# Edge weights of the second graph layer held in a PSUM bank for the product with the gathered rows

**Profile.** How to read it: one execution, slowest core, us unless ns; L and a number is a source line. 1 busy time by engine, 2 the same in 40 slices (tenths; PEclk the granted TensorE clock), 3 DMA queues, 4 the chain that set the end, 5 groups by cost and what they waited for, 6 DMA issues and landing times.

```text
span 1765.1 us, 20638 instructions
## 1 busy us (share of the span) xinstructions
PE 1235.6 (70%) x6342; PEld 1023.8 (58%) x6342; DVE 1126.1 (64%) x1759; ACT 607.8 (34%) x1199; POOL 941.0 (53%) x905
## 2 busy tenths in 40 slices
PE   5799999558999999999999999943333333333333
PEld 4688888547878787878787888732222222222221
DVE  4733446378777777777777778426666666666663
ACT  3222222314454545454545454522222121222221
POOL 1042000277565655555555564037777777777773
PEclk9899999869999999999999999975555555556555
DMA  6354446567676767777777776343333333333332
GB/s 145 121 145 135 132 133 226 179 181 216 209 233 214 235 213 227 221 229 219 224 228 221 233 211 220 85 122 105 107 105 105 107 106 107 106 108 105 106 109 58
DMA packets 103849, 286.53 MB, mean 162 GB/s; under 512 B 20805, under 2 KB 40409, under 8 KB 100661
## 3 DMA queue, kind: packets, MB, share of 16 engines
q0 software_dynamic: 56032, 169.34, 32.1%
q1 hardware_dynamic: 47774, 116.71, 21.8%
HBM read 189.33 MB, written 96.65 MB: 162 GB/s over the span
## 4 chain that ended last, share of the span: by engine, by line
PE 49%; POOL 26%; issue 12%; DMA 5%; DVE 5%; ACT 1%; SPq 1%; DVEq 0%; ACTq 0%; POOLq 0%
POOL kv L680 25%; PE banks L866 12%; PE banks L894 11%; PE banks L824 5%; PE banks L758 5%; PE banks L842 4%; DMA kv_table<-tstage 3%; PE banks L812 3%; PE banks L780 2%; PE banks L766 2%; PE banks L786 1%; POOL kv L666 1%; PE banks L834 1%; PE banks L858 1%; DMA x_all<-in_x 1%
## 5 line engine op out<-in xcount | busy, mean ns | idle before, releaser
L666 POOL DMA_INDIRECT kv<-kv_table,rows x416 | 457.9, 1101 | 295.9 <-PE banks L894 126.2
L680 POOL DMA_INDIRECT kv<-message_table,rows x416 | 445.8, 1072 | 202.2 <-issue 126.4
L983 PE MATMUL banks<-wr_r,onehot_r 128*121 128x512 f32 x416 | 193.3, 641 | 395.6 <-DVE wr_r L1585 395.6
L983 PEld LDWEIGHTS banks<-wr_r,onehot_r 128*121 128x121 f32 x416 | 125.0, 316 | 463.6 <-DVE wr_r L1585 313.0
L866 PE MATMUL banks<-wr_r,x1T_r 128*121 128x512 f32 x1248 | 323.2, 402 | 2.2 <-ACT mstage L1128 2.2
L1219 ACT ACTIVATE wr_r<-banks 128x1024 fp32r<-128x1024 f32 x104 | 106.4, 1023 | 416.6 <-DVE banks L1593 416.6
L866 PEld LDWEIGHTS banks<-wr_r,x1T_r 128*121 128x121 f32 x1248 | 216.7, 183 | 51.4 <-ACT mstage L1128 3.3
L1128 ACT ACTIVATE mstage<-banks,gate 121x256 f32<-121x256 f32 x416 | 171.1, 471 | 152.2 <-PE banks L866 134.5
L894 PE MATMUL banks<-kv,onehot_r 128*121 128x264 f32 x832 | 202.9, 393 | 0.0
L1593 DVE TENSOR_TENSOR banks<-kv,norms 128x1024 f32<-128x1024 f32 x104 | 128.0, 1230 | 91.4 <-DMA kv<-message_table,rows 91.4
L1585 DVE TENSOR_TENSOR wr_r<-banks,wr_r 128x1024 fp32r<-128x1024 f32 x104 | 127.2, 1223 | 86.1 <-ACT wr_r L1219 86.1
(11 more groups left out here) (141 smaller groups left out, 1490.5 us busy)
## 6 DMA issues: line engine op xcount, KB each, us to landing
message_table<-mstage SPq DMA_DIRECT2D x104, 484.0 KB
kv_table<-tstage SPq DMA_DIRECT2D x26, 1210.0 KB
kv<-kv_table,rows POOLq DMA_INDIRECT x416, 5.4
kv<-message_table,rows POOLq DMA_INDIRECT x416, 2.8
query_table<-qstage_r SPq DMA_DIRECT2D x26, 242.0 KB
qb_r<-query_table SPq DMA_DIRECT2D x26, 242.0 KB
kv<-in_Wr POOLq DMA_DIRECT2D x2, 2048.0 KB, 14.3
xb<-in_x SPq DMA_DIRECT2D x26, 121.0 KB
```

The costliest lines, as they stand in the source:

```text
L666: pool.indirect_dma_start(kv[:, n % 2, u, 0:2 * C], None, ktab, bass.IndirectOffsetOnAxis(ap=rows[:, 0, n, u:u + 1], axis=0)).then_inc(kv_ ...
L680: pool.indirect_dma_start(mrows[:, r.q, u, :], None, mtab, bass.IndirectOffsetOnAxis(ap=rows[:, 1, r.number, u:u + 1], axis=0)).then_inc(l ...
L983: last = mm(b_l[r.q][:NODES, 0:2 * C], onehot_r[:, r.par, u, :], rows_r[:, r.par, u, :, :].rearrange("p k c -> p (k c)"), start=(u == 0), ...
```

**Starting point.**

| | us |
|---|---|
| median of 3 runs | 1767.35 |
| lowest, highest | 1766.09, 1767.82 |
| the profiled execution: its own time | 1766.86 |
| its span, first to last instruction | 1765.1 |
| second layer in it: first copy to PSUM | 1162.56 |
| last gather issued (end) | 1742.08 |

**Reference program.**

```python
def _L1_gnn_ref(h, norm, weight, gate_weight, src, dst, rel_type):
    all_msg = jnp.einsum('nf,rfo->rno', h, weight)
    msg = all_msg[rel_type, src] * norm
    all_gate = jnp.einsum('nf,rf->rn', h, gate_weight[..., 0])
    gate = jax.nn.sigmoid(all_gate[rel_type, src])[:, None]
    msg = msg * gate
    agg = jax.ops.segment_sum(msg, dst, num_segments=n_nodes)
    return jax.nn.relu(agg)
...
x = _layernorm(x + _L0_gnn_ref(x, ..., src, dst, edge_type_5, node_type_3), axis=-1)
x = _layernorm(x + _L1_gnn_ref(x, edge_weight1, ..., src, dst, edge_type_16), axis=-1)
```

**Modification.**

`norms` is copied once, at the start of the second layer, into PSUM bank 3 as `b_norms` [128, 26, 16] (416 of the bank's 512 floats), and `weigh_rows` reads its weights there instead of in SBUF. DVE waits for this copy too before it goes on. Nothing else is altered; the arithmetic is the same.

```diff
         b_iota = bank[2][:, 0:NODES]
+        b_norms = bank[3][:, 0:ROUNDS * U].rearrange("p (j u) -> p j u", j=ROUNDS)
...
-                w = norms[:, bass.ds(r.number, 1), u].rearrange("p j u -> p (j u)").unsqueeze(2).broadcast_to([P, GU, C])
+                w = b_norms[:, bass.ds(r.number, 1), u].rearrange("p j u -> p (j u)").unsqueeze(2).broadcast_to([P, GU, C])
                 v.tensor_tensor(b_weighed[g % 2], mrows[:, r.q, u, :], w, ALU.mult).then_inc(l_weighed, 1)
...
             v.tensor_copy(b_iota, iota_n[:, :]).then_inc(const_ready, 1)
-            dve.wait_ge(const_ready, 2)
+            v.tensor_copy(b_norms, norms[:, :, :]).then_inc(const_ready, 1)
+            dve.wait_ge(const_ready, 3)
             mark(Turn(dve, 0, 2))
```

**Effect.** Change in run time: -2.5%.

The changed kernel takes 1725.19 us (median of 4 runs, 1720.44 to 1726.29) against 1767.59 for the kernel before (median of 4): a ratio of 0.9752, with a 95% interval of 0.9729 to 0.9776. 1726.7 had been predicted.

What follows compares the result with a forecast made beforehand. POOL's gathers bound the kernel; after the change a loop of 20.66 us, less 0.1, would. With 24 rounds of 20.56 and a last of 18.6, 40.6 us are saved: 1767.35 - 40.6 = 1726.7 us, range 1713 to 1736.

Steps and rivals of the forecast that it cites:

- POOL is the bound: Second layer of the kernel before: it lasts as long as 416 gathers, one behind the other.
- stretching: 98 gathers lie across a product's end and take longer than the usual 946 ns, 52.3 us in all.
- That all 416 gathers would be free: After the change, every second-layer gather on POOL was to take 0.94 to 0.96 us.
- The copy into PSUM: Added DVE copy, 128 x 416: 0.6 us, covered by DVE's 11.39 us idle before the first rows land.
- The product's price: DVE's product with one source moved to PSUM: costs 0 more, give or take 0.01 us.
- The rival with two uses of PSUM: Product reading and writing PSUM at once takes longer; at twice the time per element 1812 us; chance of slower 0.04.
- The 62 cycles more: Fixed cost of a PSUM source per product, 0.065 us, 4.9 us over the layer; left out of the sum.
- a loop of 20.66 us: Round through DVE, ACT, PE and finish, longer than POOL's 20.0 us, bounds the changed kernel; chance 0.76.
- a forecast from POOL alone: Rival that POOL stays the bound, loop 20.0 us or less: layer ends 52.3 us sooner, 1715.0 us; chance 0.13.
- The clock: PE's second eight matmuls partly run at full clock: 0.1 us a round on average, bounds 0 and 0.66.
- The last round: Final second-layer round, without a one-hot matrix (2.1 us less) and without the 0.1 us gain: 18.6 us.

Runs made afterwards that it cites:

- e7: Changed kernel with the 0 to 120 for the second layer's one-hot matrix read from SBUF instead of PSUM: 1754.49 us.
- e5: Kernel before with one more DVE instruction in finish, a copy of 242 elements from PSUM that nobody reads: 1751.56 us, ratio 0.9900.
- e9: Changed kernel with two copies of 242 elements from PSUM, which nobody reads, in front of the one-hot matrix: 1737.86 us.
- e4: Changed kernel with PE's second-layer matmuls over the high part alone, 256 columns instead of 512: 1717.41 us.
- e2: Changed kernel with DVE's finish moved behind the product of group 1 and ACT's deviation behind the high part of group 1: 1719.14 us.
- e11: Changed kernel with finish moved behind the product of group 1, measured again in five rounds: 1716.15 us, ratio 0.9704 to the kernel before.
- e10: Changed kernel with finish moved behind the product of group 1, plus two unread copies in front of the one-hot matrix: 1715.47 us.
- e1: The changed kernel run again unaltered, three rounds: 1725.97 us, ratio 0.9757 to the kernel before.
- e12: The changed kernel run again unaltered, five rounds: 1727.86 us, ratio 0.9773 to the kernel before.
- e3: Changed kernel with one unread copy of 242 elements from PSUM in finish, between the statistics and their aggregation: 1724.29 us.
- e6: Kernel before with finish moved behind the product of group 1, the weights still in SBUF: 1744.87 us.
- e8: Changed kernel with the weights of groups 0 and 3 read from SBUF as before, groups 1 and 2 from PSUM: 1732.55 us.

**Why the prediction was right, step by step.**

- **POOL is the bound; 52.3 us of it is stretching under products with two SBUF sources.** Right: 445.8 to 393.5 us. e7 and e5 show the mechanism on its own, once on another instruction, once with the product only shifted. That all 416 gathers would be free was not quite so: two small instructions of `finish` can hold one too (0.15 us in this profile, up to 1.0 in the others, see e7).
- **The copy into PSUM costs 0.6 us, hidden.** Right: 0.58 us at 1159.18, and DVE then still waits 10.85 us for the first rows.
- **The product's price is unchanged.** Right, and 11 ns to the good side (1219 against 1230). Part of the 11 is position: a product behind a wait takes longer than one straight behind other work, and 54 of 104 waited before, 6 after. Like with like (medians) it is 1234 against 1229 ns and 1223 against 1218. The rival with two uses of PSUM needed 0.47 us more and falls. The 62 cycles more for a PSUM source, from the Trainium skill's page "VectorE: DVE Perf Modes" (section "⚠️ The TRN2 errata — SBUF-src ops pay a fixed extra latency per instruction"), aren't seen in this duration either. The one-hot matrix of the second layer takes 2165 ns in the mean with `iota_n` in SBUF (e7) and 2164 with `b_iota` in PSUM.
- **POOL's gain is not all had, a loop of 20.66 us takes over.** Right, and the step that mattered: a forecast from POOL alone gave 1715.0. The usual rounds are 20.53 to 20.74, 20.63 in the mean. e9 shows that the loop binds, e4 that PE is in it, e2, e11 and e10 that without `finish` in it POOL's 20.0 is left.
- **The clock gives 0.1 us a round.** About right in the mean, with some luck, since 0.1 was a choice between 0 and 0.66, and not right in the form. The 24 rounds average 20.51 (20.56 forecast). Most gain nothing, and four of 24 come to 19.87 to 19.98. One of the four, as windows (PE, PEld, DVE, ACT, POOL busy, granted clock, DMA, GB/s):

```profile
1390.00:1393.80 3.80, 3.76 (x8) 2.41 (x8) 2.71 (x3) 1.02 (x1) 2.83 (x3) 0.50 0.36 104
1394.40:1398.00 3.60, 1.06 (x5) 0.87 (x6) 2.51 (x3) 1.02 (x1) 2.69 (x4) 0.97 0.38 109
1396.90:1399.90 3.00, 2.93 (x8) 1.79 (x8) 1.12 (x1) 1.02 (x1) 2.39 (x3) 0.68 0.45 124
```

  The first eight ran at 0.50, the clock was then granted nearly in full, and the second eight began at 1396.94 within that stretch: 2.93 us instead of 3.77. In the other 20 of the 24 rounds the second eight ran at 0.50 throughout. Over 1200 to 1680 us the granted clock averages 0.52, where the same stretch of the kernel before has 0.57, with PE busy for 173.4 and 159.5 us of it. A stretch of full clock followed 24 of the 52 groups of eight before and 10 of 52 after the change; which groups it follows, the runs don't explain.
- **The last round.** Forecast 18.6, measured 17.68 (17.6 in e1 and e12). The forecast gave this round no gain from the clock, and it had one: PE's second eight in front of it took 2.98 us at 0.66 instead of 3.77. In e3, where they took 3.77, the last round is 18.58. This and the 0.05 us a round are the 2 us by which the layer came out shorter: 531.5 from first gather to last product, against 1703.4 - 1169.9 = 533.5.
- The changed kernel's profile was 1720.4 us and not 1725 because its second layer happened to begin 3.6 us earlier than in the profile before (first gather 1166.33 against 1169.90), 3.3 us of which it was ahead at the first gather of the first layer (337.2 against 340.5).

**What to carry to other kernels.**

Where GpSimd issues one indirect gather after another and is the bound, look at the gathers that take longer than the rest and at which DVE instruction they end behind; if it takes two sources from SBUF, put the small one in a free PSUM bank. Before counting the whole gain, add up the loop that stands behind the freed engine: here it took 10 of 52 us back, and moving one block of instructions out of that loop returned 8 to 9. When an edit that only adds work makes a kernel faster, look for two engines whose instructions hold each other depending on which starts first, as here; removing the cause of the holding gains more than a lucky shift (42 us against 17).

**What the runs showed of the hardware that was not expected.**

A product of 1.23 us against gathers 1.25 us apart: whether it holds one for over 1 us or none at all is settled by which starts first, to a few hundredths of a microsecond. Of the products with two sources in SBUF that ended well into a gather, all that started at least 0.036 us ahead of it held it, and of the 23 that started from 0.015 us ahead to 0.18 behind none did (kernel before, e5, e6 and e8). The gather then ends 0.81 to 0.82 us behind the DVE instruction, whichever instruction it is. With that, 0.11 us of added work each round made 1768.8 us into 1751.6.

The first layer, which no run changes, has its own instances (profiles of the kernel before and after, instructions begun over 0.2 us before a gather and ended over 0.25 us after its start): the reduction over 1024 elements with one source, in SBUF, held none of 104; the product of `kv` with PSUM none of 52; the product of two parts of `kv` all of 50. So reading SBUF or `kv` with one source was not enough to hold a gather in this form.

An instruction that reads one source from PSUM and writes PSUM was 5 ns faster than the same with both sources in SBUF, at 1024 elements, compared at the same kind of place in the stream.
